# Three counted loops over pairs of tiles written out in full: first layer and both per-pair passes of the last feed-forward layer

## The edit

`all_rounds` no longer opens a counted loop: it calls `body` for every round from `-more` to `PAIRS + more - 1` with plain integers. The twelve or so streams that pass through it (first layer, and both passes of the feed-forward layer) are thus emitted in full, with constant semaphore counts and constant slice offsets. Nothing else is changed: same tiles, same buffers, same order of operations on every engine.

```diff
 def all_rounds(eng, ring, body, more=0):
-    for n in range(-more, ring):
-        body(n // ring, n % ring)
-    with eng.Fori(1, PAIRS // ring - 1) as i:
-        for b in range(ring):
-            body(i, b)
-    for n in range(PAIRS - ring, PAIRS + more):
+    for n in range(-more, PAIRS + more):
         body(n // ring, n % ring)
```

## What the kernel has to compute

```python
h = _layernorm(x) * (1 + ca) + sa          # x is (8, 1024, 128)
x = x + ga * _L0_attn_ref(h, wq, wk, wv, wo)   # 16 heads of 8, rope, relu
#   kv_state = einsum('blhd,blhm->blhdm', relu(k), v);  cumsum over l
#   out = (relu(q) . cumsum(kv)) / (relu(q) . cumsum(k) + eps) @ wo
h = _layernorm(x) * (1 + cb) + sb
x = x + gb * _L0_ffn_ref(h, ...)
# second layer
h = _layernorm(x) * (1 + ca) + sa
x = x + ga * _L1_attn_ref(h, Wq, Wk, Wv, Wo, bo)   # 64 heads of 64, heads attend to heads
h = _layernorm(x) * (1 + cb) + sb
# _L1_ffn_ref: y1 = _ln(h + _mha(h)), 4 heads of 32, over the batch axis of 8 at one position
#   gates = softmax(y1 @ wg); top-1 of 8 experts with a capacity; y = (y1 @ w1 + b1) @ w2 + b2
#   y2 = _ln(y1 + gate * y)
x = x + gb * _L1_ffn_ref(h, ...)
```

## The kernel as it stood

| what | value |
| --- | --- |
| median of three runs | 3254.18 us |
| the profiled execution | 3256.56 us, span 3253.7 us, 92585 instructions |
| PE busy | 2822.5 us (87%) |
| DVE busy | 2396.6 us (74%) |
| ACT busy | 1458.7 us (45%) |
| POOL busy | 785.0 us (24%) |
| DVE busy from 120 to 560 us (first layer) | 38 of every 40 us |
| PE and DVE busy from 2760 to 2800 us (first pass of the feed-forward layer) | 34.06 and 30.88 of 40 us |
| instruction queues, q8 and q14 | 4.60 and 0.58 MB, 0.6% and 0.1% of the DMA engines |

### Its profile

How to read it: one execution, slowest core, us unless ns; L and a number is a source line. 1 busy time by engine, 2 the same in 40 slices (tenths; PEclk the granted TensorE clock), 3 DMA queues, 4 the chain that set the end, 5 groups by cost and what they waited for, 6 DMA issues and landing times. The chain is left out here.

```text
span 3253.7 us, 92585 instructions
## 1 busy us (share of the span) xinstructions
PE 2822.5 (87%) x37874; PEld 2483.9 (76%) x37874; DVE 2396.6 (74%) x5212; ACT 1458.7 (45%) x3128; POOL 785.0 (24%) x888
## 2 busy tenths in 40 slices
PE   4777777389999999999999999999999985888876
PEld 2444544289999999999999999999999985778622
DVE  4999999577677677767767767776776644777499
ACT  2554544234443544444444445445434533555354
POOL 2444444101111112111111111211111111222176
PEclk7989889699999999999999999999999998999899
DMA  1000000300000000000000000000000002111133
GB/s 57 25 27 28 24 27 27 75 3 7 7 12 7 7 12 8 7 7 12 7 7 12 8 7 9 11 7 7 12 8 7 9 6 90 39 39 39 37 100 89
DMA packets 104352, 75.38 MB, mean 23 GB/s; under 512 B 8384, under 2 KB 101312, under 8 KB 103872
## 3 DMA queue, kind: packets, MB, share of 16 engines
q1 hardware_dynamic: 104000, 70.19, 7.5%
HBM read 48.21 MB, written 21.95 MB: 22 GB/s over the span
## 5 line engine op out<-in xcount | busy, mean ns | idle before, releaser
L1246 DVE TENSOR_TENSOR l_v<-l_ring,l_ks 64x512 f32<-64x512 f32 x1024 | 706.0, 689 | 452.8 <-PE l_ring L1108 439.0
L1028 ACT ACTIVATE l_qa<-l_ring 64x512 f32<-64x512 f32 x1024 | 638.2, 623 | 617.6 <-PE l_ring L1108 608.5
L1106 PE MATMUL l_ring<-l_hT_hi,l_w_hi 128*128 128x256 f32 x3072 | 897.1, 292 | 16.2 <-DVE l_qa L1260 8.4
L1108 PE MATMUL l_ring<-l_hT_hi,l_w_lo 128*128 128x256 f32 x3072 | 860.1, 280 | 0.3 <-issue 0.3
L1107 PE MATMUL l_ring<-l_hT_lo,l_w_hi 128*128 128x256 f32 x3072 | 860.1, 280 | 0.0
L1106 PEld LDWEIGHTS l_ring<-l_hT_hi,l_w_hi 128*128 128x128 f32 x3072 | 578.3, 188 | 54.8 <-DVE l_qa L1260 19.8
L998 POOL TENSOR_TENSOR l_qa<-l_qa,l_rden 128x384 f32<-128x384 f32 (+1 forms) x320 | 279.4, 885 | 1324.4 <-DVE l_rden L1258 936.5
L1108 PEld LDWEIGHTS l_ring<-l_hT_hi,l_w_lo 128*128 128x128 f32 x3072 | 579.5, 189 | 0.5 <-issue 0.5
L1107 PEld LDWEIGHTS l_ring<-l_hT_lo,l_w_hi 128*128 128x128 f32 x3072 | 579.8, 189 | 0.0
L1151 PE MATMUL l_o_ps<-l_qa,l_wo 64*128 64x128 f32 x8192 | 492.9, 272 | 1.9 <-DVE l_qa L1260 1.9
L1151 PEld LDWEIGHTS l_o_ps<-l_qa,l_wo 64*128 64x128 f32 x8192 | 469.0, 186 | 18.5 <-issue 2.0
(11 more groups left out here) (214 smaller groups left out, 3477.8 us busy)
## 6 DMA issues: line engine op xcount, KB each, us to landing
l_staged<-L_wqkv SPq DMA_DIRECT2D x32, 192.0 KB, 2.3
l_x<-x SPq DMA_DIRECT2D x64, 64.0 KB
x<-l_y SPq DMA_DIRECT2D x64, 64.0 KB
l_h<-x SPq DMA_DIRECT2D x64, 64.0 KB
l_xres<-x SPq DMA_DIRECT2D x64, 64.0 KB
l_wo<-L_wo SPq DMA_DIRECT2D x2, 2048.0 KB, 17.4
x<-l_xres SPq DMA_DIRECT2D x64, 64.0 KB
fa_x<-x SPq DMA_DIRECT2D x64, 64.0 KB
```

What stands on the lines that cost most here:

```text
L1028: last = act.activation(qa[half(ab), :, heads_of(u, par), :].rearrange("p t c s -> p c t s"), ps, ACT.Relu, scale=SCALE)
L1106: pe.matmul(ps[:, c], w_hi[:, cols], hi, start=True, stop=False)
L1108: last = pe.matmul(ps[:, c], w_lo[:, cols], hi, start=False, stop=True)
L1246: last = dve.tensor_tensor(v[half(ab), :, heads_of(u, par), :].rearrange("p t c s -> p c t s"), ps, scale, ALU.mult)
```

## Expected

DVE was taken to pace the first layer and last pass, sharing the path with PE in the first feed-forward pass. The terms 6.7 - 2.6 - 2.7 summed to +1.4 us, giving 3256 us, range 3248 to 3264.

## Measured

Written out, the kernel takes 3247.26 us (median of 13 runs, 3242.7 to 3250.86) against 3254.85 us before (13 runs beside them).

A forecast was written before the change was run, and what follows sets the result against it.

The forecast's parts named there:

- First feed-forward pass: First feed-forward pass: DVE's wait for PE before the logits copy falls from 1.65 to 1.54 us, gaining 2.6 us.
- First layer: First layer: written-out rounds take 17.62 us against 17.34 looped, as POOL's work falls on DVE's add; cost 6.7 us.
- Last pass: Last pass: rounds go from 5.01 us looped to 4.90 written out, a gain of 2.7 us over 24 rounds.
- Instruction supply: Whole kernel: the longer program needs more instruction bytes, but those queues took under 1% of the DMA engines; nothing added.

## Review

### Why the prediction was wrong

The forecast was 3256 us, a loss of 1.4 us as the sum of three terms; measured were 3247.26 us, a gain of 7.6. The main cause of the outcome: in the first feed-forward pass the loop put the offset of DVE's copy of the logits into a register, the copy started 0.12 us later, PE waited 0.21 us for it in each round, and with that wait in its rounds (0.08 us of idle time are in the same place written out) TensorE's granted clock fell to half for some three microseconds in eleven of the 24 looped rounds. Written out, the wait is gone and the clock stays at 1.00. The pass went from 362.4 to 346.1 us.

- **First feed-forward pass: the step that failed.** The prediction said that DVE's wait for PE in front of the copy is 1.65 us in the loop and 1.54 written out, "with all else alike", and priced 24 x 0.11 = 2.6 us. The pass gave 16.3. All else was not alike: the two rounds compared were both at full clock, and eleven of the looped ones were not. The eleven rounds of 10.46 to 10.89 us between them stood in the same timeline, with a mean granted clock of 0.88 to 0.93 over their 40 us stretches; above the 9.65 us of a looped round at full clock they sum to 11.7 us. With 2.7 us for the later copy (0.11 to 0.12 in 24 rounds) that is 14.4 of the 16.3; the rest lies in the first and last rounds of the pass. The sum has no term for the clock, which was a consequence of what the change removed. Two kernels show that it was: with all three loops kept and only this copy's destination made static (which leaves most logits unwritten, so it serves for timing alone), the kernel took 3239.55 us against 3254.14 before, with the clock at 1.00; with everything written out and the copy made late by a tiny copy ahead of it, it took 3260.47 us, with the clock at 0.90. A third shows that the length of the round is not enough: with everything written out and the same 0.07 us put into PE's long gap instead, the clock stayed at 1.00 and the kernel took 3244.07 us.
- **First layer: right in kind, and a little small.** The prediction said that the loop is the quicker form by 0.28 us a round, 6.7 us in all, because GpSimd's subtraction falls on DVE's add when written out. The same 24 rounds took 424.26 us in place of 416.14, 8.1 more: 6.4 from rounds of 17.60 us in place of 17.34, and 1.7 from three still longer ones, which the prediction had no term for. The last product of the layer came only 6.9 us later, because the layer happened to start 1.6 us earlier in that trace; from an add of y in round 2 on it took 8.5 us more. With only this layer looped, and the feed-forward passes written out, the kernel took 3235.91 us; with all written out and five tiny memsets to hold GpSimd back, the add went from 1.16 to 0.42 us, most rounds from 17.60 to 17.19, and the kernel took 3233.53 us. The Trainium skill, "SBUF — State Buffer", section "SBUF: two separate sides", says that VectorE and GpSimd have a port pair in common, and that, where a VectorE instruction has two inputs in SBUF and GpSimd's reads SBUF, whichever starts first has the pair to itself until it ends. By that, a few hundredths of a microsecond at the start decide, and the traces agree in the order: started 0.11 us behind the subtraction the add took 1.16 us, started 0.05 us ahead of it 0.42, and then the subtraction grew from 1.00 to 1.23. In size they show a little less than a wait for the whole rest of the other, which would have made 1.31 and 1.37.
- **Last pass: right.** The prediction said 0.11 us a round, 2.7 us in all; the round went from 5.01 to 4.89 on average, and the pass from 153.4 to 150.3 us.
- **Instruction supply: nothing was added for it, and little came.** The written-out streams fetched 0.54 MB more. Three rounds of the written-out first layer took 18.80, 17.82 and 17.89 us in place of 17.60; what held them up was not tested. The looped layer has a few longer rounds in the same places too (17.42 and 17.62 us among rounds of 17.2 to 17.3).
- **What is not accounted for.** With 8.5 us for the first layer, the stages without the second attention sum to a gain of 11.5 us, and 7.6 were measured. In the traced pair the unchanged second attention took 5.1 us more. And the kernel with only the first layer looped was 11.3 us under the fully written-out one, of which that layer explains 8.5. But in eight traces the attention took 2082.2 to 2087.7 us, with a mean of 2084.6 behind a written-out first layer (five) and 2083.7 behind a looped one (three): scatter larger than what is sought. Whether the first layer's form costs some 3 us there stays open.

### What to carry to other kernels

A loop's cost is not at its edge alone: an operand whose offset comes from the loop's register started later behind its wait here (0.67 us against 0.55), and another engine waited for just that operand. The loop can then be kept if that one operand is made static: 14.6 us here, with the loops kept, against 7.6 for writing out everything. How to do that and still write every tile's logits was not tried; with the feed-forward passes alone written out, the kernel took 3235.91 us, 18 under before. Before pricing a change by the difference of two rounds, list all rounds of the stage with the granted clock beside them; if some are a tenth longer at a lower clock, a small wait on PE may be worth many times its length. Where VectorE and GpSimd work side by side, look at which of two overlapping instructions starts first: rewriting a loop shifts the starts by hundredths of a microsecond, and that cost one layer some 6 us, where a delay put in on purpose gave 11.6 back.

### What was not expected of the hardware

- In a round of 9.5 us with two gaps on PE, 1.29 and 0.08 us, the shorter one grown to 0.15 us brought the granted clock from 1.00 to a mean of 0.90 over 250 us, at a cost of 13 us; the longer one grown to 1.36 us left it at 1.00. Both kernels had rounds of 9.59 to 9.61 us at full clock, with the same matmuls. The Trainium skill, "TensorE: Matmul & The Clock Gate", section "A second HAM failure mode: psum-queue depth-cycling", tells of a kernel in which short idle times between groups of matmuls made the clock alternate between its two levels; the alternation is seen here, and these two kernels show that where the idle time lies counts, and not only how much there is. Why this place counts is not known, nor why the clock stayed at 1.00 in the first rounds of the kernel before (up to 2811 us), which had the wait of 0.21 us too.
- DVE's copy with a register's offset started 0.67 us after the matmuls it waits for had started, and the same copy with a static one 0.54 to 0.55, inside a loop or out of it.
- Five instructions of no use on GpSimd (0.23 us a round) made the kernel 13.7 us faster.
